# Reordering the prologue of a four-layer graph network: counting, first edges, attribute ranges, clearing of sums

**Profiler page.** How to read it: one execution, slowest core, us unless ns; L and a number is a source line. 1 busy time by engine, 2 the same in 40 slices (tenths; PEclk the granted TensorE clock), 3 DMA queues, 4 the chain that set the end, 5 groups by cost and what they waited for, 6 DMA issues and landing times.

```text
span 8945.4 us, 80437 instructions
## 1 busy us (share of the span) xinstructions
PE 5070.2 (57%) x17709; PEld 3398.4 (38%) x17709; DVE 4560.5 (51%) x11322; ACT 1221.8 (14%) x4092; POOL 5223.0 (58%) x5325
## 2 busy tenths in 40 slices
PE   4444444455554159677776655556555556555555
PEld 2333332222232024344444433325555545554554
DVE  5665567666663014444444333335555555555555
ACT  3555552000000000000000000002111112111112
POOL 4666661566666730666666666664666654666664
PEclk7776777677766579788888766667777777677777
DMA  3222221333322025444444333332222223222222
GB/s 83 47 48 47 46 47 30 87 91 90 89 80 62 19 70 166 136 133 134 132 133 112 90 90 90 91 90 75 81 83 83 83 80 76 81 81 82 81 81 68
DMA packets 499429, 753.18 MB, mean 84 GB/s; under 512 B 217891, under 2 KB 351257, under 8 KB 498713
## 3 DMA queue, kind: packets, MB, share of 16 engines
q0 software_dynamic: 236352, 604.00, 24.3%
q1 hardware_dynamic: 262616, 144.15, 5.6%
HBM read 622.95 MB, written 124.79 MB: 84 GB/s over the span
## 4 chain that ended last, share of the span: by engine, by line
PE 30%; another core or an unknown queue 23%; issue 20%; DVE 12%; SPq 8%; POOL 3%; DMA 2%; DVEq 2%; ACT 1%; POOLq 0%; ACTq 0%
PE ps L301 17%; SPq L1429 7%; DVE acc L289 5%; PE ps L2019 4%; PE ps L926 3%; POOL rows L249 3%; PE ps L1319 2%; PE ps L1310 2%; DVE onehot L270 1%; DMA rows<-table2b,slots_s 1%; DVEq L275 1%; DVEq L289 1%; DVE top L519 1%; SPq L1425 1%
## 5 line engine op out<-in xcount | busy, mean ns | idle before, releaser
L289 DVE TENSOR_TENSOR acc<-acc,ps 128x257 f32 (+3 forms) x4992 | 1880.3, 377 | 2656.2 <-remote 1460.7
L301 PE MATMUL ps<-rows,onehot 128*128 128x257 f32 (+1 forms) x4992 | 1845.6, 504 | 1435.6 <-issue 714.6
L249 POOL DMA_INDIRECT rows<-table,slots_d x1664 | 1631.7, 981 | 1050.6 <-issue 485.2
L301 PEld LDWEIGHTS ps<-rows,onehot 128*128 128x128 f32 x4992 | 1069.0, 239 | 2272.3 <-issue 1312.9
L301 PE MATMUL ps<-msg,onehot 128*128 128x136 f32 (+1 forms) x4992 | 1258.1, 414 | 740.1 <-remote 374.1
L301 PEld LDWEIGHTS ps<-msg,onehot 128*128 128x128 f32 x4992 | 1003.8, 259 | 973.5 <-issue 816.1
L249 POOL DMA_INDIRECT rows<-table2f,slots_d x832 | 804.0, 966 | 764.7 <-DMA table2f<-big 326.5
L249 POOL DMA_INDIRECT rows<-table3b,slots_s x832 | 828.0, 995 | 538.6 <-DVE msg L1372 283.2
L249 POOL DMA_INDIRECT rows<-table3a,slots_s x832 | 828.5, 996 | 526.3 <-DVE msg L1372 274.3
L249 POOL DMA_INDIRECT rows<-table2b,slots_s x832 | 798.2, 959 | 437.6 <-issue 225.0
L1319 PE MATMUL ps<-big,msg 128*128 x3328 | 635.4, 351 | 631.3 <-issue 433.6
(11 more groups left out here) (310 smaller groups left out, 4185.7 us busy)
## 6 DMA issues: line engine op xcount, KB each, us to landing
table2f<-big SPq DMA_DIRECT2D x80, 640.0 KB
table2b<-msg SPq DMA_DIRECT2D x200, 256.0 KB
rows<-table,slots_d POOLq DMA_INDIRECT x1664
slots_d<-recs_d SPq DMA_DIRECT2D x832, 2.5 KB
rows<-table2f,slots_d POOLq DMA_INDIRECT x832
rows<-table2b,slots_s POOLq DMA_INDIRECT x832
rows<-table3a,slots_s POOLq DMA_INDIRECT x832
rows<-table3b,slots_s POOLq DMA_INDIRECT x832
```

The lines of the kernel that those rows point to most:

```text
L249: nc.gpsimd.indirect_dma_start(out=rows[:, j, 0:width], out_offset=None, in_=table[:, :], in_offset=bass.IndirectOffsetOnAxis(ap=slots[:, ...
L289: nc.vector.tensor_tensor(acc[:, bass.ds(b * width, width)], acc[:, bass.ds(b * width, width)], ps[:, bank + k, 0:width], ALU.add).then_in ...
L301: nc.tensor.matmul(ps[:, bank + k, 0:width], onehot[:, h, k, :], rhs, start=True, stop=True).then_inc(sem(of(s, "tile_sum")), 1)
```

**Old kernel.**

| what | us |
|---|---|
| time, median of 3 runs | 7343.73 |
| lowest and highest | 7342.86, 7353.45 |
| span of the profiled execution | 8945.4 |
| VectorE busy in it | 4560.5 |
| GpSimd busy in it | 5223.0 |
| TensorE busy in it | 5070.2 |

**Reference program.**

```python
h_fwd = h @ W_forward.T
h_rev = h @ W_reverse.T
messages = h_fwd[src] * direction[:, 0:1] + h_rev[src] * direction[:, 1:2]
scores = leaky_relu(einsum('ef,hf->eh', messages, attn_forward[0]), 0.2)
exp_scores = jnp.exp(scores - scores.max(axis=0, keepdims=True))
sum_exp = segment_sum(exp_scores, dst, num_segments=N)
norm = exp_scores / (sum_exp[dst] + 1e-10)
outs = [segment_sum(messages * norm[:, hd:hd + 1], dst, num_segments=N) for hd in range(H)]
# then, for L0..L3:  x = layernorm(x + layer(x, edges))
```

**Patch.** The 26 counting rounds are written out, with two masks in turn, and a round waits for the one before the last. The matmuls for the first edges of the tiles are issued ahead of those for their blocks, with a semaphore step of their own. VectorE takes the ranges of the attributes between the comparison that feeds these matmuls and their result, then works out the first edges (in another buffer) and announces them, and only then copies the blocks. `acc` is cleared by VectorE after the bound of the scores, no longer by GpSimd after the first edges are known.

```diff
         def count_bin(dve, b):
 
-            kbf, mask, scan, rank = scratch_gd
-            nc.vector.tensor_scalar(mask, kbf, iota[:, bass.ds(b, 1)], 0.0, ALU.is_equal, ALU.add,
-                                    accum_out=cnt[:, bass.ds(b, 1)]).then_inc(sem("gd_count"), 1)
-            dve.wait_ge(sem("gd_count"), b + 1)
+            kbf, *_ = scratch_gd
+            mask = scratch_gd[1 + b % 2]
+            after(dve, "gd_count", b - 1)
+            nc.vector.tensor_scalar(mask, kbf, iota[:, b:b + 1], 0.0, ALU.is_equal, ALU.add,
+                                    accum_out=cnt[:, b:b + 1]).then_inc(sem("gd_count"), 1)
...
                 .then_inc(sem("sort_ge"), 1)
-            dve.wait_ge(sem("sort_blocks"), 1)
+        def blocks_of_tiles(dve, link):
+
+            dve.wait_ge(sem("sort_blocks"), 2)
             for half in range(2):
...
             for half in range(2):
-                ge = tile_ge[0:NB - 1, half * (T // 2):(half + 1) * (T // 2)]
-                nc.tensor.matmul(ps[:, 4 + half, 0:T // 2], ones[0:NB - 1, :], ge, start=True, stop=True)
-                last = nc.tensor.matmul(ps[0:1, 6 + half, 0:T // 2], tend[0:NB - 1, 2:3], ge, start=True, stop=True)
+                last = nc.tensor.matmul(ps[0:1, 6 + half, 0:T // 2], tend[0:NB - 1, 2:3],
+                                        tile_ge[0:NB - 1, half * (T // 2):(half + 1) * (T // 2)], start=True, stop=True)
+            last.then_inc(sem("sort_blocks"), 1)
+            for half in range(2):
+                last = nc.tensor.matmul(ps[:, 4 + half, 0:T // 2], ones[0:NB - 1, :],
+                                        tile_ge[0:NB - 1, half * (T // 2):(half + 1) * (T // 2)], start=True, stop=True)
             last.then_inc(sem("sort_blocks"), 1)
...
             pool.sem_inc(sem("gd_scattered"), 1)
-            pool.wait_ge(sem("gd_done"), 1)
-            pool.memset(acc[:, :], 0.0).then_inc(sem("acc_clear"), 1)
             pool.wait_ge(sem("attr_ranged"), 1)
...
-            with dve.Fori(0, BINS) as b:
+            for b in range(BINS):
                 count_bin(dve, b)
+            dve.wait_ge(sem("gd_count"), BINS)
...
             sort_tiles(dve, link)
 
+            both = attr_sb.rearrange("p (f w) -> p w f", w=2)
+            link(nc.vector.tensor_reduce(small[:, 0:2], both, AX.X, ALU.max))
+            link(nc.vector.tensor_reduce(small[:, 2:4], both, AX.X, ALU.min))
+            dve.sem_inc(sem("attr_ranged"), 1)
+            dve.wait_ge(sem("sort_blocks"), 1)
...
-            first_f = tile_ge[0:1, :]
+            first_f = rows[0:1, :, :].rearrange("p a b -> p (a b)")[:, 2 * EC:2 * EC + T]
...
             dve.sem_inc(sem("gd_known"), 1)
+            blocks_of_tiles(dve, link)
             ranking = nc.vector.value_load(unsorted[0:1, 0:1])
...
-            dve.sem_inc(sem("gd_done"), 1)
-
-            both = attr_sb.rearrange("p (f w) -> p w f", w=2)
-            link(nc.vector.tensor_reduce(small[:, 0:2], both, AX.X, ALU.max))
-            link(nc.vector.tensor_reduce(small[:, 2:4], both, AX.X, ALU.min))
-            dve.sem_inc(sem("attr_ranged"), 1)
...
             link(nc.vector.memset(max0[:, :], LOWEST))
-            dve.wait_ge(sem("acc_clear"), 1)
+            link(nc.vector.memset(acc[:, :], 0.0))
...
-                dve.wait_ge(sem("sort_blocks"), 2)
+                dve.wait_ge(sem("sort_blocks"), 3)
```

**Estimate beforehand.** The prediction took VectorE's prologue and the release of record loads to set the first stage's start: 11 us from counting plus about 5 from first edges, about 16 us earlier, giving 7328 us, between 7314 and 7342.

**Effect.** Change in run time: -0.22%.

The changed kernel took 7331.59 us (median of 9 runs, 7325.98 to 7346.49), the kernel before in the same comparisons 7349.18 us (9 runs, 7342.11 to 7360.84). The ratio is 0.9978, with a 95% interval of 0.9969 to 0.9988: about 16 us faster (9 to 23).

The account below looks back on a forecast made before the run.

Parts of the forecast that it names:

- Two masks and a later wait end the idle time between the counting rounds: VectorE's counting rounds in the prologue: nearly all 0.43 us idle gaps go, 25 x 0.43, about 11 us, wholly on the path.
- First edges ahead of blocks release the loads about 5 us sooner.: Prologue behind the counting: first edges' pair about 3.2 us earlier, copies after; records and GpSimd released about 5 us sooner.
- sum to 15.5 us: VectorE's prologue: 11 + 3.7 (ranges) + 2.8 (first edges) + 3.6 (slow operation) - 5.6 (its own clearing).
- the slow step: Tiny VectorE operation on two words, 3.83 us under GpSimd's clearing; claimed to go, entered as 3.6 us.
- 1.7 us of waiting on top: VectorE's wait for the first rows, before the first stage of edges: 1.7 us claimed to go too.
- GpSimd comes up to 20 us sooner, but then waits for records, which move by 16.: GpSimd before the first gather: up to 20 us sooner, then waiting for records; first stage starts about 16 us earlier.
- Profiled gaps may be longer than those of a plain run, so the real gain may be 12.: Caution on the whole gain: idle gaps in the profile may overstate a plain run's, leaving 12 us instead of about 16.
- VectorE's clearing could hold back the first gathers.: Strongest opposite case, first stage of edges: ring starts out of step, loses more than the prologue won, ending at 7362 us.

**Why the prediction came out, and which of its steps did not.**

The main cause: the first edges of the tiles are known sooner, which starts the loads of records 14.6 us and the first gather 14.4 us sooner (75.03 for 89.46 us), and what lies behind the first gather takes as long as before (7257.6 us to the end, in the kernel before 7258.7 us, where profiles of other variants lie between 7251 and 7276). The measured gain was 16 us (9 to 23), as the forecast had it: 7328 us was 16 less than 7344, and the measured 7331.59 stands beside 7349.18. With 78 counting rounds added, the first gather came 72.8 us later and the time rose by 71 us, so a shift of the first gather shows in the time one to one, within about 15 us. Unless said otherwise, times of the kernel before are from its second profile here, whose span of 7348.2 us fits the plain runs.

- **Two masks and a later wait end the idle time between the counting rounds, which gives 11 us, wholly on the path.** Three things differ. The counting got 13.2 us shorter, not 11: rounds start 0.97 us apart instead of 1.49, as the next pass also starts over the read of the accumulator. Most of this didn't come from the masks and the wait. In the two runs that put extra rounds behind the 26, the first extra one still waits for the round just before it, in written-out code. It starts 1.08 to 1.09 us after it, so the larger part, about 0.40 of 0.52 us a round, goes with writing the `Fori` loop out. And only 9.35 us reached the path: the totals of the counts, small matmuls on TensorE, are there at 53.79 instead of 63.14 us. They waited for the table of nodes, whose last results ScalarE copied out until 52.90 us, and VectorE's wait for them grew from 1.48 to 5.29 us. With four more rounds put behind the 26, counting took 3.85 us longer, and the first gather came no later (74.57 for 75.03 us). With the old counting loop in the changed kernel the first gather came 10.0 us later, not 13. That 9.35 lies near 11 is partly luck: the counting gained more than was forecast, and the table held back the rest.
- **First edges ahead of blocks release the loads about 5 us sooner.** Right. From the totals to the first edges it took 16.0 us before (63.14 to 79.12) and 10.8 us after (53.79 to 64.58), 5.2 us less. Together with 9.35 us this is 14.5 us, which is the whole shift.
- **On VectorE the counting, the ranges, the first edges and the slow step under the clearing, less the clearing itself, sum to 15.5 us, with 1.7 us of waiting on top.** This sum should not have been made, as three of its terms are not on the path. The ranges, the slow step and the clearing lie behind the release of the first edges, in the 6.5 us until the first gather and the further 6.6 us until the first rows are there. The kernel before with only the ranges and the clearing moved had its first gather at 89.50 (before 89.46), its first step at 96.06 (before 96.04) and a ratio of 1.0000 (0.9991 to 1.0009). The change without these two parts had 0.9972 (0.9962 to 0.9982), as good as the whole. That the sum came out near 16 us as well was a coincidence. In the kernel before VectorE waited 1.39 us for the first rows, and its first step moved by 14.2 us (81.82 for 96.04), with the rows, not by 17. In the changed kernel that slack is used up: VectorE's clearing ended at 81.78 us, and its first step followed at once, where ScalarE had begun on the rows at 81.60.
- **"GpSimd comes up to 20 us sooner, but then waits for records, which move by 16."** Right in kind: the first gather keeps its distance from the first load of records, whatever GpSimd does in between. It was 6.3 to 6.7 us in the three profiles with the clearing on GpSimd, 6.4 to 6.7 in the five without. The records moved by 14.6 us.
- **"Profiled gaps may be longer than those of a plain run, so the real gain may be 12."** Not needed. The profile at hand had a span of 8945 us against 7344 of a plain run, but in a second profile with a span of 7348 us the counting, the totals, the first gather and the first step came at the same times within about 0.4 us; the difference lay in the stages behind them.
- **VectorE's clearing could hold back the first gathers.** It did not: beside the 5.56 us of clearing on VectorE, gathers took 0.95 us each, at their usual distance of 1.25 us.

What the ranges did at their new place was slightly bad: they hold VectorE until 61.1 us. Without them there, it took 6.73 instead of 7.46 us from the totals to the first step on the first edges.

**What to carry to other kernels.**

When several parts of a prologue get shorter, find the one event that releases the next stage, and count only what comes ahead of it; here work behind it cost nothing on GpSimd or VectorE as long as it ended before the data that the event asked for. Ahead of it, take the second-latest input of each join from the trace before a term is entered in full: here the table of nodes was finished only 8.4 us before the totals began (53.43 and 61.87 us; about 10 us in the first profile), so a longer gain of the counting could not count. A gap between the rounds of a `Fori` loop need not be the price of the wait that ends it: here the same wait in written-out code left 0.04 of the 0.43 us. A gain that fits the sum isn't yet evidence for its terms; one run with each half of the change told them apart.

**What the runs showed of the hardware.**

A VectorE operation on 128x2 words took 3.83 and 3.72 us while GpSimd cleared 128x6600 words, and ended with that clearing (a third case, started nearer its end, took 1.73 us); without it the same operation took 0.17 us. Two reductions over 128x1612 words under such a clearing, in the run that put it back on GpSimd, kept their 1.83 us. The Trainium skill, "GPSIMD Engine Reference", section "Key points", says that GpSimd shares its SBUF interfaces with VectorE and collides with those VectorE instructions that run in a 2-port performance mode or read two SBUF inputs. That one kind of VectorE instruction was held and another not agrees with it, though no row here names the mode of either.

TensorE's granted clock by stretches, two of the changed kernel and then one of the kernel before, second profile (us, busy us and instructions of PE, PEld, DVE, ACT and POOL, granted clock, DMA share, GB/s):

```profile
48.00:54.00 6.00, 4.51 (x35) 3.82 (x34) 0.67 (x3) 3.22 (x18) 0.00 (x0) 1.00 0.19 58
54.00:62.00 8.00, 4.70 (x9) 1.36 (x10) 7.11 (x20) 0.00 (x0) 0.00 (x0) 0.54 0.16 46
```

```profile
62.00:72.00 10.00, 6.45 (x17) 2.27 (x18) 3.03 (x16) 0.00 (x0) 0.00 (x0) 0.50 0.01 2
```

The totals now follow right behind the table of nodes, at the full clock of 2.4 GHz (granted 1.00), and their first pair of matmuls took 0.40 us; in the kernel before they came after 8.88 us without work for TensorE, and the same pair took 0.60 us at the 1.2 GHz level (granted 0.50). The totals thus delivered 0.84 us after their first matmul began instead of 1.27 us, a small gain that comes with the shorter counting. The matmuls for the first edges, later, ran at about the 1.2 GHz level in both (granted 0.54 from 54 to 62 us in the changed kernel, 0.50 from 62 to 72 us in the kernel before).
